# Moving the high part of Gelu, the gates' floor and the constants to other engines in a fused adaLN transformer block

## The diff under test

ACT makes the high part of Gelu itself: Gelu writes its full value into one of six halves of the probabilities' buffer (idle in the FFN), and a second ACT instruction copies it rounded into the high part; POOL's copy is gone, and the low part on DVE reads the new place. The floor of the gates leaves DVE: ACT copies the gates unscaled, POOL floors them in four operations on one tile of 512 elements a partition, and four DMAs spread them; the constants, too, are finished on POOL, in the fifth unit. POOL's splits of the FFN weights wait for the row maximum of their unit, one a unit. The second norm's first statistics and its application come one unit earlier on DVE; the next batch's statistics come earlier in the FFN, the inverse deviations are ordered accordingly with semaphores for each norm, and constants are added on POOL after the halves' Gelus. In the second half of the FFN, the down projections of its first two tiles are interleaved in halves of four chunks. In the diff, hunks that only rename semaphores or shift a buffer's index are left out.

```diff
@@ -75,6 +75,7 @@
         prob = sb("prob", [P, 3, S])
+        gate_own, gate_sgn = h32[:, 0, :], h32[:, 1, :]
...
@@ -232,6 +231,9 @@
+        def gelu_of(n):
+            return prob[:, (n % 6) // 2, (n % 2) * HALF:(n % 2 + 1) * HALF]
         def own_half(b):
@@ -273,9 +275,11 @@
-            sp.wait_ge(gate_copied, 1)
+            sp.wait_ge(gate_floor, 2)
             for b in range(B):
-                sp.dma_start(gates[other_half(b), b, :, :], gates[own_half(b), b, :, :]).then_inc(gates_spread, 16)
+                src = gate_own[own_half(b), :].rearrange("p (v n) -> p v n", v=2)
+                for half in (own_half(b), other_half(b)):
+                    sp.dma_start(gates[half, b, :, :], src).then_inc(gates_spread, 16)
             wait(sp, v_psum, 0, T)
...
@@ -330,16 +334,30 @@
-            def gelu_high(b, n):
-                wait(pool, gelu_ready, b, n + 1)
-                G.tensor_scalar(gt_hi[:, n % HC, :], f32s[:, n % 3, :], 1.0, 1.0, ALU.mult, ALU.mult)\
-                    .then_inc(ghi_ready, 1)
             def ffn_const(b, t):
...
                 G.tensor_tensor(xt, xt, consts[:, b, 1, :], ALU.add).then_inc(x2c_ready, 1)
+            def floor_gates():
+                pool.wait_ge(gate_copied, 1)
+                G.tensor_scalar(gate_sgn, gate_own, 0.0, -0.5, ALU.is_ge, ALU.add).then_inc(gate_sign, 1)
+                pool.wait_ge(gate_sign, 1)
+                G.tensor_tensor(gate_own, gate_own, gate_sgn, ALU.mult).then_inc(gate_abs, 1)
+                pool.wait_ge(gate_abs, 1)
+                G.tensor_scalar(gate_own, gate_own, 4.0, 0.5, ALU.mult, ALU.max).then_inc(gate_floor, 1)
+                pool.wait_ge(gate_floor, 1)
+                G.tensor_tensor(gate_own, gate_own, gate_sgn, ALU.mult).then_inc(gate_floor, 1)
+            def finish_consts():
+                pool.wait_ge(row_added, 1)
+                pool.wait_ge(gates_spread, 16 * 2 * B)
+                G.tensor_tensor(consts[:, 1, :, :], consts[:, 0, :, :], gates[:, 1, :, :], ALU.mult).then_inc(const_other, 1)
+                pool.wait_ge(const_other, 1)
+                G.tensor_tensor(consts[:, 0, :, :], consts[:, 0, :, :], gates[:, 0, :, :], ALU.mult).then_inc(consts_ready, 1)
@@ -351,33 +369,35 @@
                         divide_by_sum(b, s)
+                    if b == 0 and s == 1:
+                        floor_gates()
+                    if b == 0 and s == 4:
+                        finish_consts()
                     if b == 0 and s >= T:
+                        wait(pool, nmax_ready, b, s + 1)
                         split_ffn(s - T)
+                    if s == UNITS - 1:
+                        inv_std(b, 2)
                     if s >= 10:
...
                 attn_const(b, 6)
-                inv_std(b, 2)
                 attn_residual(b, 5)
...
                 attn_residual(b, 6)
-                for n in range(HC):
-                    gelu_high(b, n)
-                    if n == 0:
-                        attn_residual(b, 7)
-                    if n == 2:
-                        inv_std(b, 3)
-                    if n >= 4:
-                        ffn_const(b, n - 4)
+                attn_residual(b, 7)
                 for t in range(TH):
-                    if b + 1 < B and t in (1, 2):
-                        inv_std(b + 1, t - 1)
+                    ffn_const(b, t)
+                if b + 1 < B:
+                    inv_std(b + 1, 0)
+                inv_std(b, 3)
+                if b + 1 < B:
+                    inv_std(b + 1, 1)
+                for t in range(TH):
                     add_result(pool, G, b, t)
-                for n in range(HC, 2 * HC):
-                    gelu_high(b, n)
-                    if n >= HC + 4:
-                        ffn_const(b, n - HC)
+                for t in range(TH, T):
+                    ffn_const(b, t)
                 for t in range(TH, T if b + 1 < B else T - 1):
@@ -406,15 +426,13 @@
             def qk_bias(b, j):
...
                 wait(act, qk_psum, b, j + 1)
-                if b and j < 3:
-                    wait(act, glo_ready, b - 1, 2 * HC - 2 + j)
                 if j >= 3:
...
                 if m < 2:
-                    a = A(f32s[:, (j + 1) % 3, :], src, ACT.Identity, scale=QSCALE, bias=bq_scaled[:, m:m + 1])
+                    a = A(f32s[:, j % 3, :], src, ACT.Identity, scale=QSCALE, bias=bq_scaled[:, m:m + 1])
                 else:
-                    a = A(f32s[:, (j + 1) % 3, :], src, ACT.Identity, bias=cols_sb[:, C_BK + m - 2:C_BK + m - 1])
+                    a = A(f32s[:, j % 3, :], src, ACT.Identity, bias=cols_sb[:, C_BK + m - 2:C_BK + m - 1])
                 a.then_inc(qk32_ready, 1)
             def v_high(b, t):
@@ -432,6 +450,8 @@
             def softmax_exp(b, u):
                 wait(act, nmax_ready, b, u + 1)
+                if b and u < 3:
+                    wait(act, glo_ready, b - 1, 2 * HC)
                 if u >= 3:
@@ -445,20 +465,19 @@
-            def double_gates():
+            def copy_gates():
                 act.wait_ge(gate_psum, 1)
-                for g in range(B):
-                    last = A(gates[own_half(g), g, :, :], a_bank(0, "gate", 0)[own_half(g), :]
-                             .rearrange("p (v n) -> p v n", v=2), ACT.Copy, scale=2.0)
-                last.then_inc(gate_copied, 1)
+                A(gate_own[:, :], a_bank(0, "gate", 0)[:, :], ACT.Copy).then_inc(gate_copied, 1)
             def gelu(b, n):
                 wait(act, f1_psum, b, n + 1)
-                if n >= 3:
-                    wait(act, glo_ready, b, n - 2)
-                A(f32s[:, n % 3, :], s_bank(n % 4), ACT.Gelu,
+                if n >= 6:
+                    wait(act, glo_ready, b, n - 5)
+                A(gelu_of(n), s_bank(n % 4), ACT.Gelu,
                   bias=cols_sb[:, C_B1 + n % HC:C_B1 + n % HC + 1]).then_inc(gelu_ready, 1)
+                wait(act, gelu_ready, b, n + 1)
+                A(gt_hi[:, n % HC, :], gelu_of(n), ACT.Copy).then_inc(ghi_ready, 1)
...
@@ -623,6 +642,8 @@
                     wait(dve, y_ready, b - 1, T - 1 + i)
+                elif i == 0:
+                    dve.wait_ge(gates_spread, 16 * 2 * B)
                 V.scalar_tensor_tensor(o1[:, i % 2, :], a_bank(b, "pv", i)[:, 0:E], rinv[:, T + i:T + i + 1],
@@ -637,7 +658,7 @@
             def gelu_low(b, n):
                 wait(dve, ghi_ready, b, n + 1)
-                V.tensor_tensor(gt_lo[:, n % HC, :], f32s[:, n % 3, :], f(gt_hi[:, n % HC, :]), ALU.subtract)\
+                V.tensor_tensor(gt_lo[:, n % HC, :], gelu_of(n), f(gt_hi[:, n % HC, :]), ALU.subtract)\
                     .then_inc(glo_ready, 1)
             def mod_columns(n):
@@ -648,25 +669,6 @@
                 V.tensor_scalar(c, c, 1.0, None, ALU.add).then_inc(mod_ready, 1)
-            def finish_gates():
-                g2 = gates[:, :, :, :].rearrange("p b v n -> p (b v n)")
-                tmp = f32s[:, 0:2, :].rearrange("p a n -> p (a n)")
-                dve.wait_ge(gates_spread, 16 * B)
-                V.scalar_tensor_tensor(tmp, g2, -1.0, g2, ALU.mult, ALU.max).then_inc(gate_abs, 1)
-                dve.wait_ge(gate_abs, 1)
-                V.tensor_scalar(g2, g2, 0.0, -0.5, ALU.is_ge, ALU.add).then_inc(gate_sign, 1)
-                dve.wait_ge(gate_sign, 1)
-                V.scalar_tensor_tensor(g2, tmp, 0.5, g2, ALU.max, ALU.mult).then_inc(gates_ready, 1)
-            def finish_consts():
-                dve.wait_ge(row_added, 1)
-                dve.wait_ge(gates_ready, 1)
-                V.tensor_tensor(consts[:, 1, :, :], consts[:, 0, :, :], gates[:, 1, :, :], ALU.mult).then_inc(const_other, 1)
-                dve.wait_ge(const_other, 1)
-                V.tensor_tensor(consts[:, 0, :, :], consts[:, 0, :, :], gates[:, 0, :, :], ALU.mult).then_inc(consts_ready, 1)
@@ -696,7 +698,7 @@
                         row_recip(b, s)
-                    if s == UNITS:
+                    if s == UNITS - 1:
                         norm_apply(b, 2)
@@ -716,29 +718,26 @@
                                                 ALU.add).then_inc(row_added, 1)
-                    if b == 0 and s == 8:
-                        finish_gates()
-                    if b == 0 and s == 10:
-                        finish_consts()
-                    if s == UNITS - 1:
+                    if s == UNITS - 2:
                         norm_stats(b, 2)
...
                 attn_gated(b, T - 1)
+                if b + 1 < B:
+                    norm_stats(b + 1, 0)
                 for n in range(HC):
...
                         norm_apply(b, 3)
+                if b + 1 < B:
+                    norm_stats(b + 1, 1)
                 h_split(b, 6)
+                ffn_gated(b, 0)
                 h_split(b, 7)
-                ffn_gated(b, 0)
-                if b + 1 < B:
-                    norm_stats(b + 1, 0)
                 ffn_gated(b, 1)
                 if b + 1 < B:
-                    norm_stats(b + 1, 1)
```

(34 more changed lines are left out.)

## The program it belongs to

```python
mod = (silu(c) @ wmod).reshape(2, 6, 1, -1)
sa, ca, ga, sb, cb, gb = (mod[:, i] for i in range(6))
ga = (2 * (ga >= 0) - 1) * maximum(abs(ga), 0.25)      # and gb likewise
h = layernorm(x) * (1 + ca) + sa
x = x + ga * attention(h)
h = layernorm(x) * (1 + cb) + sb
x = x + gb * (gelu(h @ w1.T + b1) @ w2.T + b2)

# attention(h), one head of width 256, D_K = 128, SCALE = 0.25
Q, K, V = split(h @ c_attn_w + c_attn_b, 3)
base = softmax(Q[..., :D_K] @ K[..., :D_K].T * SCALE)
bias = tanh((base @ V[..., :D_K]) * cam_gate) @ K[..., :D_K].T * SCALE * layer_weight
out = softmax(Q @ K.T * SCALE + bias) @ V @ c_proj_w + c_proj_b
```

## The kernel as it stood

| | |
|---|---|
| time, median of 3 runs | 329.53 us (329.5 to 329.62) |
| the profiled execution's own time | 329.29 us |
| its span in the trace | 327.4 us |
| busy: TensorE (PE) | 312.4 us, 95% |
| busy: VectorE (DVE) | 228.6 us, 70% |
| busy: ScalarE (ACT) | 136.0 us, 42% |
| busy: GpSimd (POOL) | 117.9 us, 36% |

### Its profile

The page is one execution under the profiler, slowest core; times in us unless marked ns, Lnnn a source line. Parts: engine busy times, 40 slices in busy tenths (PEclk is TensorE's granted clock), DMA queues, the critical chain, the costliest instruction groups (busy, mean ns, idle before and its releaser), DMA issues.

```text
span 327.4 us, 5160 instructions
## 1 busy us (share of the span) xinstructions
PE 312.4 (95%) x2004; PEld 282.5 (86%) x2004; DVE 228.6 (70%) x430; ACT 136.0 (42%) x228; POOL 117.9 (36%) x143
## 2 busy tenths in 40 slices
PE   2899999989999999999999999999999999999986
PEld 2688989877999998888899888888998999889885
DVE  4986688899775486897762789897563584891541
ACT  2445575644324335414522486545622344520500
POOL 2401222270564453745831131230023132843651
PEclk9999999999999999999999999999999999999999
DMA  7910100600000000001001000000000000001001
GB/s 233 369 41 2 32 2 1 235 23 0 2 0 2 0 4 0 0 18 48 2 16 48 3 1 2 0 0 2 0 2 0 2 0 2 1 0 66 0 18 49
DMA packets 7832, 10.04 MB, mean 31 GB/s; under 512 B 640, under 2 KB 6528, under 8 KB 7808
## 3 DMA queue, kind: packets, MB, share of 16 engines
q1 hardware_dynamic: 7808, 9.71, 8.8%
HBM read 7.35 MB, written 2.10 MB: 29 GB/s over the span
## 4 chain that ended last, share of the span: by engine, by line
PE 65%; DVE 16%; POOL 7%; issue 6%; ACT 3%; DMA 1%; SPq 0%; POOLq 0%; DVEq 0%
PE a_ps L186 11%; PE a_ps L188 11%; PE a_ps L187 11%; PE s_ps L186 7%; PE s_ps L188 7%; PE s_ps L187 7%; PE t_ps L881 7%; POOL pt_hi L335 3%; DVE nmax L613 3%; POOL x_all L342 2%; DVE pt_lo L640 2%; PE t_ps L784 2%; DMA wmod_raw<-wmod 1%; ACT prob L437 1%; DVE ht_lo L574 1%
## 5 line engine op out<-in xcount | busy, mean ns | idle before, releaser
L429 ACT ACTIVATE pt_hi<-t_ps 128x512 fp32r<-128x512 f32 x64 | 34.9, 596 | 63.3 <-PE t_ps L881 63.2
L613 DVE TENSOR_REDUCE nmax<-s_ps 128x1 f32<-128x1024 f32 x32 | 39.0, 1219 | 17.6 <-PE s_ps L188 17.4
L307 POOL TENSOR_SCALAR prob<-prob,rinv 128x1024 f32<-128x1024 f32 x16 | 18.0, 1128 | 73.5 <-DVE rinv L617 73.5
L437 ACT ACTIVATE prob<-s_ps,nmax 128x1024 f32<-128x1024 f32 x32 | 35.8, 1118 | 17.5 <-DVE nmax L613 17.3
L640 DVE TENSOR_TENSOR pt_lo<-f32s,pt_hi 128x512 fp32r<-128x512 f32 x32 | 29.6, 943 | 17.5 <-POOL pt_hi L335 17.5
L607 DVE TENSOR_TENSOR pt_lo<-t_ps,pt_hi 128x512 fp32r<-128x512 f32 x64 | 40.9, 681 | 0.0
L186 PE MATMUL a_ps<-w_hi,pt_hi 128*128 128x256 f32 x128 | 37.0, 289 | 2.6 <-DVE pt_lo L640 1.8
L186 PE MATMUL s_ps<-k_hi,q_hi 128*128 128x512 f32 x96 | 38.3, 399 | 0.0
L460 ACT ACTIVATE f32s<-s_ps,cols_sb 128x512 f32<-128x512 f32 x32 | 22.1, 691 | 37.9 <-PE s_ps L188 32.1
L188 PE MATMUL s_ps<-k_hi,q_lo 128*128 128x512 f32 x96 | 37.7, 393 | 0.0
L187 PE MATMUL s_ps<-k_lo,q_hi 128*128 128x512 f32 x96 | 37.5, 391 | 0.0
(11 more groups left out here) (117 smaller groups left out, 741.3 us busy)
## 6 DMA issues: line engine op xcount, KB each, us to landing
x_all<-x SPq DMA_DIRECT2D x4, 512.0 KB, 9.1
w_raw<-w_t SPq DMA_DIRECT2D x2, 1024.0 KB, 6.3
out<-x_all SPq DMA_DIRECT2D x16, 128.0 KB, 1.7
wmod_raw<-wmod SPq DMA_DIRECT2D x1, 1024.0 KB, 10.1
wmod_raw<-wmod SPq DMA_DIRECT2D x1, 512.0 KB, 4.5
wattn_raw<-w_attn SPq DMA_DIRECT2D x1, 512.0 KB, 6.5
wvt_raw<-wv_t SPq DMA_DIRECT2D x1, 256.0 KB, 7.7
wp_raw<-wp SPq DMA_DIRECT2D x1, 256.0 KB, 7.8
```

The costliest lines, as they stand in the source:

```text
L307: G.tensor_scalar(prob[:, u % 3, :], prob[:, u % 3, :], rinv[:, u:u + 1], 1.0, ALU.mult, ALU.mult).then_inc(pnorm_ready, 1)
L429: A(pt_hi[:, (u // 2) % 2, 4 * g:4 * g + 4, (u % 2) * P:(u % 2 + 1) * P], t_bank(b, "p", 2 * u + g)[:, :].rearrange("p (t n) -> p t n", n= ...
L437: A(prob[:, u % 3, :], s_ps[u % 2][:, :], ACT.Exp, bias=nmax[:, u:u + 1], accum_out=rsum[:, u:u + 1]).then_inc(exp_ready, 1)
L613: V.tensor_reduce(nmax[:, u:u + 1], s_ps[u % 2][:, :], AX.X, ALU.max, negate=True).then_inc(nmax_ready, 1)
```

## Expected

TensorE was taken to bound the kernel nearly everywhere; its waits given back, 1.8 + 0.6 + 1.2 = 3.6 us, less 0.6 for new waits, made about 3.0 us, to 326.5 us, between 325.0 and 328.8; faster 0.82.

## Timing with the edit

The kernel now needs 1.6% less time.

| | before | after |
|---|---|---|
| time, median | 329.51 us (327.76 to 329.62, 4 runs) | 323.64 us (323.32 to 325.94, 4 runs) |
| ratio, with its 95% interval | | 0.984 (0.9814 to 0.9867) |
| the profiled execution's own time | 329.29 us | 323.65 us |
| its span | 327.4 us | 321.9 us |

A forecast was written before the change was run, and what follows sets the result against it.

The forecast's parts named there:

- 2.4 in the FFN: FFN: 1.8 us of TensorE's waits before a gelu's low part, plus 0.6 of 0.8 us before a gated output frees a bank.
- 1.2 in attention: Attention: gates' three operations leave DVE in front of a row maximum; 1.2 of TensorE's 1.6 us wait before transposes counted.
- 0.6 for new waits: Taken off the gain: 0.6 us for small new waits where statistics, copies and POOL's added work fall.
- 1.8 us: FFN: TensorE's whole listed wait before a gelu's low part, 1.8 us, counted as given back.
- 0.6 of the 0.8 us waited for a bank: FFN: TensorE waits 0.8 us before a gated output frees a bank; about 0.6 us counted as given back.
- the 4.2 us of TensorE's listed waits: TensorE's waits touched by the change: 1.8 us and 0.8 us in the FFN, 1.6 us before transposes in attention.
- The discounts: Only 3.6 of 4.2 us of TensorE's waits counted, then 0.6 us taken off for small new waits.
- The other side: Second norm's statistics on DVE wait for POOL's residual, delay a row maximum 2.5 us a batch; near 331.0 us; slower 0.11.
- named as a help: End of the FFN: two tiles' first halves keep TensorE fed meanwhile; no size of its own given.

## Review

### Why the prediction had the direction right and the size wrong

The main cause of the gain is that Gelu's high part went from POOL to ACT. With that alone, in the three old buffers, the kernel took 326.1 instead of 329.42 us: 3.3 us of the 5.9. The rest is mostly the holding back of POOL's weight splits (1.4 us alone by the medians, 1.2 by TensorE's starts). These two and the gates on POOL, with nothing else, gave 324.16 us against 323.64 for the whole change. The forecast was 3.0 us: 2.4 in the FFN, 1.2 in attention, less 0.6 for new waits. By the distance between TensorE's starts the FFN gave 3.5, attention 1.4, and no new wait came.

**The FFN: right mechanism, too small.** The prediction said that ACT idles 0.67 us between two Gelus, that a copy of about 0.55 us fits there, and that TensorE then no longer waits for low parts; it counted 1.8 us, and 0.6 of the 0.8 us waited for a bank. The copy took 0.63 us (the estimate came from copies out of PSUM, this one reads SBUF), so it fitted into the gap with 0.04 us to spare; Gelu and copy repeat every 1.36 us, just TensorE's pace, and all these waits went. Where POOL had taken 1.03 us for a last high part and DVE 1.21 for the low part, they now take 0.63 on ACT and 0.69 on DVE. By the distance between TensorE's starts this was worth 3.5 us, not 2.4. The prediction called POOL late and slow and did not say why: at the end of the FFN POOL's additions of constants between the last four copies made each chunk about 1.7 us, against 1.36 between Gelus, while a copy without them took 0.62. Moving the copy took it out of that queue; whether moving the additions alone would have done as well was not tried.

**The step that failed: the sum was built from listed waits.** The prediction took the 4.2 us of TensorE's listed waits as all that could be given back. A wait of TensorE in the profile starts at the recorded end of the matmul before, which lies about 0.16 us after the point where the next one could have started (records of 0.28 us at a spacing of 0.12). The wait of 1.10 us at the end was a late start of 1.25. Over the eight listed waits the 4.2 us were 5.5 us of late starts, and a ninth late start of 0.13 us was listed for the weight load only.

**The discounts did not come.** Of the 4.2 us only 3.6 was counted, and 0.6 more was taken off for new waits. After the change TensorE's late starts outside the first 45 us add up to 0.65 us, all in attention, where there were 5.6, and none is new.

**Attention: right sum, wrong cause.** 1.2 us was counted for taking the gates' operations off DVE. Moved to POOL alone, they brought nothing: 329.67 us, ratio 0.9995 (0.9973 to 1.0017). TensorE's first late start there ended at 71.05 us, before the gates' first operation began (71.74 us in the chain of the kernel before). What held it up was DVE's update of the queries, which took 3.9 us while POOL split the FFN weights, and 2.3 us with the splits held back. Holding them back alone gave 327.7 us, ratio 0.9964 (0.994 to 0.9988). With the gates moved but the splits free, the splits cost 1.6 us as a late start; with both moved, 0.33 us is left. So the gates' move pays about 0.2 us by starts, and only once the splits are held: holding alone leaves one late start of 0.55 us there, both leave 0.33. That the sum came near (1.2 counted, 1.4 found) was luck: the edit that it was counted for has little part in it.

**The other side.** The fear was that the second norm's statistics, a unit earlier on DVE, hold up a row maximum by 2.5 us a batch. In the trace after no start of TensorE is late there. The interleaved down projections, named as a help, brought nothing: in plain order 323.82 us. The six buffers and the new order in the FFN's middle together can be worth the two late starts of 0.3 us that remain when only the high part, the gates and the splits are moved; which of them removes these was not tried. The trace with the high part alone on ACT points to the order: there the late matmul (143.44 us) follows a gated output that DVE makes behind both of its last splits of the normalized input (142.97 us, 0.42 long), and in the kernel after DVE makes that output between the two.

### What to carry to other kernels

On an engine whose records overlap, as TensorE's do here, price a pause by the distance between starts, not by the listed wait. Before crediting a wait to the longest operation near it, see which operation ahead of it took longer than its like elsewhere, and what the neighbouring engine did meanwhile. Look for an engine with an idle gap of the length of what is to be moved: here a copy of 0.63 us in ACT's gap of 0.67 us cost nothing, and DVE's last low parts then ran with POOL idle. And see what else stands in the queue of a late engine: it may be that, and not its own operation, that makes it late.

### What the runs showed of the hardware

DVE slows beside POOL by operation, not evenly: with POOL's splits beside it, a 128x256 cast took 1.27 us instead of 0.29 and a 128x256 subtraction 0.72 instead of 0.42, while the row maximum, read from PSUM, took 1.21 to 1.22 us either way. The Trainium skill, "SBUF — State Buffer", section "Who interferes with whom", says that a DVE instruction with two SBUF inputs contends with a POOL instruction that reads SBUF, that casts can too, that the later one blocks, and that a reduction never does. The traces agree for the subtraction and the cast: each ended 0.15 to 0.27 us after the operation of POOL that was running when it began. For a reduction that reads SBUF no run here shows it, as the row maximum reads PSUM.

ACT's copy of 128x512 shows no such spread: it took 0.632 to 0.636 us in all 32 cases of the kernel after, where POOL's had taken from 0.617 to 1.109 in the kernel before.
